# Half as many weight buffers, and a list built between two outputs, in an attention and expert layer

**Profile.** One profiled execution on the slowest core, in us unless ns is written; L12 is line 12 of the kernel. 1 busy time (PEld: TensorE's weight loads), 2 busy tenths in 40 slices (PEclk: granted clock), 3 DMA queues, 4 the chain that ended last, 5 costly groups with the idle time before them and its releaser, 6 DMA issues.

```text
span 235.4 us, 4547 instructions
## 1 busy us (share of the span) xinstructions
PE 211.1 (90%) x1190; PEld 156.1 (66%) x1190; DVE 140.2 (60%) x516; ACT 118.6 (50%) x293; POOL 96.9 (41%) x158
## 2 busy tenths in 40 slices
PE   7999799999999999999999999999997593999900
PEld 7977456756766665765775676677776492898800
DVE  3694463583774775565559748354677874287810
ACT  2607445565475465555563464547446451477600
POOL 3804002208306405603312421752576677167770
PEclk9999999999999999999999999999999979599975
DMA  4999999999999999999100156960116856577400
GB/s 124 275 250 145 297 200 235 211 205 189 219 207 206 209 208 200 198 204 167 43 1 6 42 198 224 317 231 2 37 58 203 284 180 210 162 232 244 153 11 0
DMA packets 56264, 39.95 MB, mean 170 GB/s; under 512 B 6045, under 2 KB 51744, under 8 KB 56240
## 3 DMA queue, kind: packets, MB, share of 16 engines
q1 hardware_dynamic: 53968, 35.41, 69.1%
q0 software_dynamic: 2272, 4.27, 6.4%
HBM read 7.57 MB, written 22.09 MB: 126 GB/s over the span
## 4 chain that ended last, share of the span: by engine, by line
PE 73%; SPq 11%; issue 4%; DVE 3%; POOL 2%; DMA 1%; ACT 1%; POOLq 1%; ACTq 0%
PE ps_mix L980 23%; PE ps_st L970 19%; PE ps_max L946 6%; SPq L313 5%; PE ps_st L1025 3%; SPq L308 3%; PE ps_max L991 3%; PE ps_r L1007 3%; PE ps_x L933 2%; PE ps_x L1052 2%; POOL out L401 2%; SPq L258 2%; PE ps_max L1075 2%; PE ps_r L1000 2%; DMA block_in<-expert_rows 1%
## 5 line engine op out<-in xcount | busy, mean ns | idle before, releaser
L970 PE MATMUL ps_st<-qT,keysT 128*128 128x512 f32 x192 | 67.7, 467 | 0.0
L980 PE MATMUL ps_mix<-probsT,xn 128*128 128x512 f32 x128 | 64.8, 595 | 0.0
L393 POOL DMA_INDIRECT expert_rows<-pay,position x32 | 32.0, 1000 | 54.4 <-DVE nxt L568 46.4
L769 ACT ACTIVATE probsT<-ps_st 128x512 f32<-128x512 f32 x64 | 38.1, 595 | 30.7 <-PE ps_st L970 28.7
L401 POOL DMA_INDIRECT out<-block_out,block_in x39 | 38.6, 991 | 34.1 <-DVE block_out L648 23.1
L504 DVE TENSOR_REDUCE neg_max<-ps_max 128x1 bf16<-128x1024 f32 x30 | 36.7, 1224 | 16.3 <-PE ps_max L946 15.7
L970 PEld LDWEIGHTS ps_st<-qT,keysT 128*128 128x128 f32 x192 | 34.2, 189 | 17.4 <-issue 11.0
L980 PEld LDWEIGHTS ps_mix<-probsT,xn 128*128 128x128 f32 x128 | 22.5, 190 | 6.4 <-ACT probsT L769 2.2
L803 ACT ACTIVATE hiddenT<-ps_st,block_w 128x128 f32<-128x128 f32 x58 | 18.1, 364 | 7.9 <-PE ps_st L1052 7.5
L946 PE MATMUL ps_max<-keysT,qT 128*128 128x512 f32 x60 | 20.1, 416 | 0.6 <-DVE neg_max L504 0.6
L1052 PE MATMUL ps_st<-block_T,block_w 128*128 128x128 f32 x116 | 20.4, 304 | 0.3 <-ACT block_T L796 0.3
(11 more groups left out here) (136 smaller groups left out, 324.9 us busy)
## 6 DMA issues: line engine op xcount, KB each, us to landing
expert_rows<-pad_rows SPq DMA_DIRECT2D x64, 264.0 KB, 8.4
block_w<-w_sb SPq DMA_DIRECT2D x21, 321.0 KB, 3.2
block_w<-w_sb SPq DMA_DIRECT2D x18, 193.0 KB, 3.2
block_in<-expert_rows SPq DMA_DIRECT2D x39, 66.0 KB, 2.1
w_sb<-in_L_ffn_w SPq DMA_DIRECT2D x1, 1024.0 KB, 11.4
w_sb<-in_L_ffn_w SPq DMA_DIRECT2D x2, 512.0 KB, 11.1
out<-block_out,block_in POOLq DMA_INDIRECT x39, 2.4
x_all<-in_L_attn_x SPq DMA_DIRECT2D x2, 256.0 KB, 3.0
```

Source lines behind the costliest of these rows:

```text
L393: pool.indirect_dma_start(out=table[:, :], out_offset=bass.IndirectOffsetOnAxis(ap=position[:, r % 2, j:j + 1], axis=0), in_=pay[:, r % 2, ...
L769: act.activation(probsT[:, c, :], ps_st[c % 2], ACT.Exp).then_inc(exp_ready, 1)
L970: last = pe.matmul(ps_st[c % 2], keysT[:, kh, at:at + P], qT[:, g % 3, qh, :], start=(i == 0), stop=(i == 2))
L980: pe.matmul(ps_mix[:, :], xn[:, (g // PER_BATCH) * KC + c, :], probsT[:, c, :], start=(c == 0), stop=(c == KC - 1)).then_inc(mixed, 1)
```

**Starting point.**

- time, median of 3 (range): 237.17 us (236.6 to 237.17)
- the profiled execution: 237.17 us, span 235.4 us
- TensorE, VectorE, ScalarE, GpSimd busy: 90%, 60%, 50%, 41% of the span
- slots of the last list written: 186.80 to 187.06 us
- GpSimd scatters blocks 12 to 20: 189.90 to 201.07 us, one each 1.27 us
- GpSimd scatters blocks 21 to 38: first starts at 205.89, last at 228.36 us
- row loads of blocks 21 and 38 issued: 197.71 and 218.49 us
- granted TensorE clock, 200 to 204 us, 204 to 208, 208 to 224: 0.50, 0.75, 1.00

**Computes.**

```python
x = x + attention(layernorm(x), Wq, Wk, Wv)      # x: 4 x 1024 x 128, softmax over 1024 keys
h = layernorm(x)
scores = softmax(h @ w_router + b_router)        # 8 experts
e, p = argmax(scores), max(scores)               # one expert for each of the 4096 tokens
y = relu(h @ w1[e] + b1[e]) @ w2[e] + b2[e]      # 128 -> 256 -> 128
return x + y * p
```

**Patch.** The ring of weight buffers has 6 in place of 12. For the last eighteen blocks SyncE reads both lists into registers first, loads three blocks' weights, and then issues each block's rows followed by the weights of the block three further on; before, it read the slots, loaded four blocks' weights and rows, read the experts, and then issued rows and weights of the same block in turn. On VectorE, the outputs of blocks 12 and 13, which stood behind the whole last list, are placed before its first part and between its parts.

```diff
-    RING, WRING = 12, 12
+    RING, WRING = 12, 6
...
-            AHEAD = 4
+            AHEAD = 3
             sp.wait_ge(listed, 3)
             last_slots = slots_from(mybir.EngineType.SP, FINAL, BLOCKS - FINAL)
-            for n in range(AHEAD):
-                load_weights(FINAL + n, expert_of(last_slots[n]))
-            sp.wait_ge(rows_out[1], scattered(9))
-            for n in range(AHEAD):
-                load_rows(FINAL + n, last_slots[n])
             sp.wait_ge(experts_listed, 1)
             last_experts = experts_from(mybir.EngineType.SP)
-            for n in range(AHEAD, BLOCKS - FINAL):
+            for n in range(AHEAD):
+                load_weights(FINAL + n, last_experts[n])
+            sp.wait_ge(rows_out[1], scattered(9))
+            for n in range(BLOCKS - FINAL):
                 load_rows(FINAL + n, last_slots[n])
-                load_weights(FINAL + n, last_experts[n])
+                if n + AHEAD < BLOCKS - FINAL:
+                    load_weights(FINAL + n + AHEAD, last_experts[n + AHEAD])
...
             place_rows(LAST)
-            list_blocks(2, (0, 1))
-            for t in range(12, BLOCKS):
+            output_of(12)
+            list_blocks(2, (0,))
+            output_of(13)
+            list_blocks(2, (1,))
+            for t in range(14, BLOCKS):
                 output_of(t)
```

**Estimate beforehand.** The ring of six was to bound the last blocks by a loop through SyncE's queue: last row load 235.9, plus 6.6 us (242.5), plus 7.0 us gives span 249.5, time 251.3 us; predicted 251, range 245 to 257.

**Effect.** Slower: a run takes 7.5% more time than it did.

| | before | after |
|---|---|---|
| time, median of 4 (range) | 236.88 us (235.68 to 237.17) | 254.25 us (253.38 to 256.74) |
| ratio, 95% interval | | 1.0746 (1.0664 to 1.0828) |
| profiled execution, span | 237.17, 235.4 us | 254.25, 252.3 us |
| reading of slots begins | 188.93 us | 190.54 us |
| row loads of blocks 21, 25, 36, 38 issued | 197.71, 201.53, 215.67, 218.49 | 198.91, 207.48, 235.28, 236.5 |

A forecast was written before the change was run, and what follows sets the result against it.

The forecast's parts named there:

- The loop and its rate: Last eighteen blocks: six weight buffers close a loop over two row loads, 4.9 to 5.3 us, 2.55 us per block, not 1.27.
- The start: Before block 21: slots read about 1.5 us later, list about 1.7 us later, first row load moves from 197.71 to about 199.2.
- TensorE's stall under the list: Blocks 12 and 13: outputs finished before the list free TensorE from a 3 us stall that nobody downstream feels.
- The end: After row 38 (235.9): last three blocks take 6.6 us (242.5), then 7.0 us from last scatter's start to end, as before.
- The other way that the forecast allowed for: Last blocks: biases run ahead, SyncE never waits, later list and saved register stop cancel, 236.8 us; chance of same time 0.02.

**Why the kernel became slower, and where the prediction held and missed.**

**The main cause.** The changed kernel issues, ahead of the rows of block n+1, the weights of block n+3, and with six buffers these must wait until block n-3 has had its bias added. TensorE reaches block n-3's second layer only after it has transposed block n-1. So each row load waits for the processing of the row load two before it, and from the weights of block 27 on the blocks run at 2.53 us each in place of 1.31 in the kernel before. The row load of block 38 goes out 18.0 us later than before (236.5 against 218.49); 5.95 us of this are there at block 25, from the later start and the first gated wait, and 12.06 us come with the thirteen blocks behind it. With twelve buffers and everything else of the change kept, the kernel took 238.1 us (ratio 1.0066 to the kernel before, 236.51 us); with seven, 241.3 us; with six, 254.25 us. Cutting the ring to six in the kernel before, where no weight load runs ahead of its rows, took 239.84 us. With six buffers there and SyncE's new queue order as well, the list left in its old place, it took 256.74 us. It is the ring size together with the look-ahead of three blocks that costs: the new order alone is within 0.66% of the kernel before, and the small ring alone costs 1.5%, at the start.

**The loop and its rate: held, by terms that cancelled.** The forecast was a loop over two row loads of 4.9 us at full clock and 5.3 with the clock at half, 2.55 us a block (its own times for the row loads of blocks 25 and 36, 207.4 and 234.9 us, are 2.50 apart). The mean was 2.53. That it came so near is in part luck, as the terms under it were off both ways. The row load was taken to be 2.59 us from issue to transpose, from the first row load of the kernel before, with three more issued right behind it; in the loop it takes 1.96 us (207.48 to 209.44), 1.92 of it until the rows land. Transpose to end of bias was put at 1.56 us and took 1.67 (209.44 to 211.11), and the full-clock round is 4.42 us in place of 4.9. Against that, other rounds are longer than forecast. The chain of waits shows one at 216.46 - 211.22 = 5.24 us, and one at 227.84 - 220.88 = 6.96 us, of which 3.54 us is a single row landing. The lines (start us, us, what) are that landing, TensorE's transpose, first layer and second layer, and the bias:

```profile
221.56 3.54 DMA block_in<-expert_rows
...
225.13 0.47 PE ps_t L1042
225.61 0.93 PE ps_st L1054 x4
226.54 0.87 PE ps_max L1077 x4
227.43 0.30 DVE block_y L643
```

The three TensorE pieces here take 2.27 us, at a granted clock of 0.51 in the stretch 224 to 228 us; in the round at 206.80 to 211.22 us they took 1.35 us, at 1.00. So half clock adds 0.9 us to a round, where the forecast had 0.4. The eleven blocks from 206.80 to 234.60 us took 27.8 us, 3.5 us more than at 4.42 us for two; 1.6 us of this are the late row and 1.7 us TensorE's slower pieces in the rounds of 5.24 and 6.96 us. The granted clock was 0.50 in three stretches, 214.3 to 217.7, 221.1 to 227.9 and 231.4 to 234.8 us, and 1.00 between them. TensorE had been busy 3.33 us of 6.6, 1.42 of 3.2 and 1.51 of 3.3 before they began, with no gap over 1.8 us. That the idle time in the loop makes the clock fall fits this, but isn't shown: with seven buffers TensorE was busy 4.66 us of the 8 from 216 to 224 us and the clock stayed at 1.00. The Trainium skill, TensorE: Matmul & The Clock Gate, Part 1, The HAM clock gate, has TensorE at 1.2 GHz after idle time and at 2.4 GHz after sustained work; the trace agrees in that the granted clock was 0.50 from 200 to 204 us, behind a stretch from 196 to 200 us without any work, and 1.00 from 208 to 212 us, behind 3.94 us of work from 204 to 208 us. For a DMA issued by GpSimd, the Trainium skill, DMA: Bandwidth & Descriptors, Anatomy of one DMA, gives about 2.0 us fixed plus bytes over 436 GB/s; as an estimate that would be 2.16 us for the 66 KB of a row block, and the 1.92 us measured on SyncE's queue is 0.24 us less.

**The start: held.** The slots were forecast to be read about 1.5 us later, and were read 1.61 us later (190.54 against 188.93), since the weight load of block 20 waited for block 14's output. The list was forecast 1.7 us later and came 1.9 us later (188.67 against 186.80). The first row load was forecast at 199.2 us and came at 198.91; the first one held back by the loop at 207.4, and came at 207.48; the last at 235.9, and came at 236.5.

**TensorE's stall under the list: mis-sized, without effect.** The forecast said that taking two outputs ahead of the list frees a 3 us stall. TensorE's waits for a bias in that stretch were 2.37 us before, and 0.52 and 1.25 us after, so 0.6 us were freed. GpSimd's scatters of blocks 12 to 20 end near 201.8 us, 0.7 us later than before and without a pause between them, so this moved nothing.

**The end: this step failed.** The forecast took 6.6 us from the last row load to the last output, and put GpSimd's wait for its own earlier scatters at nothing: the last scatter was to start at once. The output took 6.9 us, and the scatter started 1.9 us after it. The last three rows go out 0.6 us apart, without weights between them, so the last outputs come 0.9 to 1.1 us apart, and GpSimd's timeline shows it falling behind at 1.27:

```profile
240.11 0.97 POOL L400 DMA_INDIRECT out<-block_out,block_in  x1 [0.85 <-DVE block_out L647]
241.39 0.97 POOL L400 DMA_INDIRECT out<-block_out,block_in  x1 [0.30 <-DVE block_out L647]
242.66 0.97 POOL L400 DMA_INDIRECT out<-block_out,block_in  x1 [0.30 <-DVE block_out L647]
243.94 0.97 POOL L400 DMA_INDIRECT out<-block_out,block_in  x1 [0.30 <-issue]
245.22 0.97 POOL L400 DMA_INDIRECT out<-block_out,block_in  x1 [0.30 <-issue]
```

Block 38's output was ready at 243.36 us. Of the 2.8 us between the forecast span of 249.5 and the measured 252.3, this queue is 1.9; the later last row load is 0.6, and the slower last three blocks 0.3. The forecast time was 251 us, the measured 254.25, inside the range of 245 to 257.

**The other way that the forecast allowed for**, that the biases run far enough ahead and SyncE never waits (236.8 us), is nearly what the kernel with twelve buffers shows: 238.1 us, with the first row load at 197.68 us against 197.71 before. With six they do not run ahead, because the bias of a block is tied, through TensorE's order, to the rows of a block two further on.

**What to carry to other kernels.**

A ring's size can't be judged without the place of its refill in the issuing queue. Write down what a refill waits for, which later load that block's last use stands behind on the compute engine, and how many loads are issued between the two; if the loop's length over that number exceeds the issue step, the queue runs at the loop's pace. Here it was 4.4 us over two (2.2, and 2.53 with the slower rounds) against 1.27, with a seventh buffer 4.4 over three (1.5, and 1.59 measured), and with each block's weights issued behind its own rows six buffers cost only 2.9 us once, at the start.

**What the runs showed of the hardware that was not expected.**

In each of the six kernels one or two row loads among blocks 31 to 34 land far later than their neighbours: 3.54 us against 1.92 in the changed kernel, 3.27 against 1.89 with seven buffers, 4.01 us with twelve, and 3.53 us in the kernel before. Plain load doesn't explain it: the DMA engines moved 108 GB/s in that stretch of the changed kernel (220 to 224 us), and 161 from 212 to 216 us, where a row load landed in 1.94 us. The kept traces show two things more. Of the sixteen signals that such a load sends as its parts land, fifteen came within 1.90 us in the changed kernel, and only the last at 3.54; with twelve buffers it was 1.97 and 4.01. And in all six kernels a packet of 16 KB on queue 8, which the page lists as `q8 instruction`, runs during the late load: from 222.02 to 223.45 us in the changed kernel (load issued at 221.56), from 211.98 to 213.78 with twelve buffers (211.52). That this packet holds up one part of the load fits all six, but no run takes it away, so the cause isn't shown.

In the kernel with twelve buffers SyncE's weight issue just behind the late load took 2.07 us in place of 0.49, and GpSimd stood idle for 1.21 us later on. What lengthened the issue stays open; so does the small remainder of 0.66% of that kernel over the one before, to which this stall may belong.
